# Attention scores in halves, and other orders of work in a state-space block

## What was changed

Each call of `scores` makes one half (two heads) instead of all four. The first half of the next pair's first sequence runs between the two down projections of the stage before; the second sequence's halves stand between the products within a chunk. Each half is masked by a call of its own, and a new semaphore `within_mm` frees `gs` for the next mask. On VectorE the keys come before the addition of the mixer, and the normalisation of pair k+2 is split around the second feed. On ScalarE `kc` is copied before the squares of the second half of h, the scalings of the quantised branch move among the gates, and its SiLU moves into the front. One of four transposes of the keys is left out, since nothing reads its chunk. In the prologue memsets go first, and the keys and queries come before the second convolution.

```diff
-            def scores(k, b):
+            def scores(k, b, c_):
...
                 if cur:
-                    scores(k, 0)
+                    scores(k, 0, 1)
                     if has_n:
                         pe.wait_ge(dt_ready, n + 1)
...
                     outputs_within(k, 0, 0)
+                    scores(k, 1, 0)
                     outputs_within(k, 0, 1)
+                    scores(k, 1, 1)
...
                     outputs_from_state(k, 0, 1)
-                    scores(k, 1)
...
                         normalised_to_features(k, W0[:, SEQ * b:SEQ * b + SEQ], b)
-                    quantised_branch(k, par, 1)
...
                     gate_up(k, W2, 0, 1)
+                    quantised_branch(k, par, 1)
...
+                pe.wait_ge(kc_ready, n + 1)
+                pe.wait_ge(qc_ready, 3 * (n + 1))
+                pe.wait_ge(sz_ready, 2 * n + 2)
                 if cur:
                     pe.wait_ge(ff_ready, 3 * k + 3)
-                    for b in range(BP):
-                        down(k, b)
+                    down(k, 0)
+                scores(n, 0, 0)
+                if cur:
+                    down(k, 1)
...
+                if has_n:
+                    evacuate_kc(n)
                 if cur and has_n:
                     squares(k, 1)
                     norm_of_h(k, slice(0, NT), NT, k + 1)
                 if has_n:
-                    evacuate_kc(n)
-                    if cur:
-                        scale_quantised(k, par, 0)
                     evacuate_qc(n, W2 if cur else W0)
...
-                    scale_quantised(k, par, 1)
                     last_tap(n, 1, nxt)
...
                     silu_u(0)
-                if cur and not has_n:
+                if cur:
                     scale_quantised(k, par, 0)
...
                     gate(2)
+                if cur and has_n:
+                    scale_quantised(k, par, 1)
...
-                    front(k + 2, par, z_last)
+                    front(k + 2, par, z_last, silu_g if cur else lambda: None)
...
+                    keys(W0)
+                    queries(W0)
                     convolve(n, nxt, 1, W2)
-                if has_n:
...
+                if cur:
+                    mask_scores(k, 0, 1)
+                    advance_state(k, 0)
+                    if has_n:
+                        guard_squares()
+                        sum_decays()
+                    mask_scores(k, 1, 0)
+                    if has_n:
+                        half_angles()
+                    mask_scores(k, 1, 1)
+                    add_skip(k, par, 0)
+                    gate_outputs(k, par, 0)
+                    advance_state(k, 1)
...
                 if cur and has_n:
+                    key_steps()
+                    keys(W2)
+                    add_mixer(k, par, 0)
+                    queries(W2)
                     add_mixer(k, par, 1)
...
                 if cur and has_norm(k):
-                    normalise(k + 2, par)
+                    normalise(k + 2, par, range(NT // 2))
                 if cur:
                     feed(1)
+                if cur and has_norm(k):
+                    normalise(k + 2, par, range(NT // 2, NT))
...
                     add_down(k, 0)
+                if has_n:
+                    mask_scores(n, 0, 0)
```

More of the change, by code:

```diff
@@ L143, in build @@
         rho = sb("rho", [P, BP, DH, CB - 1])
-        keT = sb("keT", [P, CB, P])
+        keT = sb("keT", [P, CB - 1, P])
         gs = sb("gs", [P, NH, SEQ])
@@ L182, in build @@
             "kc_ready qd_ready qa_ready qc_ready q0_ready ke_ready")
-        (keT_mm, keT_ready, g_mm, gs_ready, ku_mm, state, o_mm, skip_added, yg_ready, out_mm, h_ready,
+        (keT_mm, keT_ready, g_mm, gs_ready, within_mm, ku_mm, state, o_mm, skip_added, yg_ready, out_mm, h_ready,
          h_sq, h_ln, h_rstd, hn_ready, hnT_mm, hnT_ready, gu_mm, gsilu, ff_ready, down_mm,
          gq_mm, g_scaled, g_wscaled, g_bias, g_ready, s_ready, sg_done, res_ready) = sems(
-            "keT_mm keT_ready g_mm gs_ready ku_mm state o_mm skip_added yg_ready out_mm h_ready "
+            "keT_mm keT_ready g_mm gs_ready within_mm ku_mm state o_mm skip_added yg_ready out_mm h_ready "
             "h_sq h_ln h_rstd hn_ready hnT_mm hnT_ready gu_mm gsilu ff_ready down_mm "
@@ L295, in stage @@
                 n = k + 1
-                if has_norm(k):
+                if has_cur(k) and has_norm(k):
                     norm_factors(k + 2)
@@ L315, in stage @@
                     nc.gpsimd.tensor_scalar(rx[:, :, MID:OWN], rx[:, :, MID:OWN], 0.0, None, ALU.min).then_inc(block_diff, 1)
+                    if not has_cur(k):
+                        norm_factors(k + 2)
                     blocks = "p c (k t) -> p c k t"
@@ L432, in keys_to_tokens @@
             def keys_to_tokens(k, b):
-                for j in range(CB):
+                for j in range(CB - 1):
                     i_ = transpose(Y[:, P * j:P * j + P], ke[:, CB * b + j, :], ident)
                 i_.then_inc(keT_mm, 1)
-            def scores(k, b):
[L440 to L451, removed]
+            def scores(k, b, c_):
+                W = (W1, W2)[c_]
+                last = [None, None]
+                for j in range(CB):
+                    for i in range(NSUB):
+                        s0 = SUB * i
+                        for e in range(2):
+                            r = slice(32 * (2 * c_ + e), 32 * (2 * c_ + e) + 32)
+                            last[e] = mm(W[s0:s0 + SUB, SEQ * e + P * j + s0:SEQ * e + P * j + P],
+                                         kc[r, CB * b + j, s0:s0 + SUB], qc[r, CB * b + j, i, s0:], start=True, stop=True)
+                last[0].then_inc(g_mm, 1)
+                last[1].then_inc(g_mm, 1)
             def state_terms(k, b):
@@ L475, in outputs_within @@
                         hh = 2 * c_ + e
-                        mm(W0[DH * e:DH * e + DH, SEQ * c_ + P * j:SEQ * c_ + P * j + P],
-                           uT[:, CB * b + j, DH * hh:DH * hh + DH], gs[:, hh, P * j:P * j + P], start=(j == 0),
-                           stop=(j == 0), skip_group_check=True)
+                        i_ = mm(W0[DH * e:DH * e + DH, SEQ * c_ + P * j:SEQ * c_ + P * j + P],
+                                uT[:, CB * b + j, DH * hh:DH * hh + DH], gs[:, hh, P * j:P * j + P], start=(j == 0),
+                                stop=(j == 0), skip_group_check=True)
+                i_.then_inc(within_mm, 1)
             def outputs_from_state(k, b, c_):
@@ L581, in stage @@
                     project(W2, win[:, DI + P:2 * DI], nxt, u_mm)
-                if cur:
-                    pe.wait_ge(kc_ready, k + 1)
-                    pe.wait_ge(qc_ready, 3 * (k + 1))
-                    pe.wait_ge(sz_ready, 2 * k + 2)
                 if has_n:
@@ L721, in evacuate_keys @@
                 reused(act, ku_mm, 2 * k + b)
-                A(keT[:], chunks(Y[:]), ACT.Copy).then_inc(keT_ready, 1)
+                A(keT[:], chunks(Y[:, 0:P * (CB - 1)]), ACT.Copy).then_inc(keT_ready, 1)
             def evacuate_u(n, half, W):
@@ L792, in last_tap, with front @@
                   scale=c(C_CW + TAPS * c_ + TAPS - 1)).then_inc(u_tap, 1)
-            def front(m, par, between):
+            def front(m, par, between, beside):
                 for b in range(BP):
@@ L802, in front @@
                 A(bc[:], Y[:, TAPS - 1:TAPS - 1 + BCW], ACT.Identity, bias=c(C_BCB), scale=c(C_BCW + TAPS - 1)).then_inc(bc_tap, 1)
+                beside()
                 act.wait_ge(bc_conv, 3 * m + 3)
@@ L822, in stage @@
                     act.preload_act_table_set("silu_and_others")
-                    front(n, nxt, lambda: None)
+                    front(n, nxt, lambda: None, lambda: None)
                 if has_n:
-                    if not cur:
-                        last_tap(n, 0, nxt)
                     act.wait_ge(dt_ready, n + 1)
@@ L837, in stage @@
                     A(sr[:], sr[:], ACT.Exp, scale=-1.0).then_inc(sr_steps, 1)
+                    if not cur:
+                        last_tap(n, 0, nxt)
                     for i, (fn, arg) in enumerate(((ACT.Ln, {}), (ACT.Exp, {"scale": 0.5}), (ACT.Ln, {"bias": tiny[:]}),
@@ L927, in stage @@
                     evacuate_u(n, 0, W1)
+                if cur and not has_n:
+                    scale_quantised(k, par, 1)
                 if cur:
                     gate(2)
+                if cur and has_n:
+                    scale_quantised(k, par, 1)
                 if has_n:
@@ L935, in stage @@
                     evacuate_keys(n, 0)
-                if cur:
-                    silu_g()
                 if has_norm(k):
-                    front(k + 2, par, z_last)
+                    front(k + 2, par, z_last, silu_g if cur else lambda: None)
                 elif has_n:
                     z_last()
+                    silu_g()
+                else:
+                    silu_g()
             stages(act, stage)
```

(83 more changed lines are left out.)

## The program it belongs to

```python
xn = layernorm(x)
z, xBC, dt_raw = split(rms(xn) @ in_proj_w.T)
u, B, C = split(silu(conv4(xBC)))          # B, C are normalised per token
dt = softplus(dt_raw + dt_bias)
for t:                                     # oscillator state, 4 heads x 64 x 16
    S = 1 / (1 + dt**2 * A)
    w = S * (w - dt * A * y + dt * B * u); y = y + dt * w; o = y . C
h = xn + ((o + D * u) * silu(z)) @ out_proj_w.T
h = h + (silu(rms(h) @ gate_w.T) * (rms(h) @ up_w.T)) @ down_w.T
g = silu(quantised_linear(xn))             # int8 weights, one scale per token
out = x + h * g
```

## Where the time went without the edit

| what | value |
|---|---|
| time, median of 3 runs | 543.46 us (543.35 to 545.13) |
| profiled execution | 544.04 us, span 542.2 us |
| granted TensorE clock, mean | 0.951 of full speed |
| TensorE matmul busy | 450.9 us, 83% |
| VectorE busy | 388.6 us, 72% |
| ScalarE busy | 326.8 us, 60% |
| GpSimd busy | 209.3 us, 39% |
| chain that ended last | TensorE 43%, VectorE 34%, issue 11%, ScalarE 7% |
| one stage, start of down to start of down | 309.08 to 370.57 us, 61.5 us |

### Its profile

One profiled execution on the slowest core, in us unless ns is written; L12 is line 12 of the kernel. 1 busy time (PEld: TensorE's weight loads), 2 busy tenths in 40 slices (PEclk: granted clock), 3 DMA queues, 4 the chain that ended last, 5 costly groups with the idle time before them and its releaser, 6 DMA issues.

```text
span 542.2 us, 12594 instructions
## 1 busy us (share of the span) xinstructions
PE 450.9 (83%) x5136; PEld 290.3 (54%) x5136; DVE 388.6 (72%) x659; ACT 326.8 (60%) x591; POOL 209.3 (39%) x202
## 2 busy tenths in 40 slices
PE   0735688999898989897989989899889998898795
PEld 0312375448644666446844577347654486457644
DVE  5889288778869778775878779697788589635522
ACT  1662885866575765864477666758468575950261
POOL 4141720907245260906218080533509060723006
PEclk9956999999899989998899998999899999999899
DMA  6020000013001020012000120010200020002001
GB/s 208 18 77 0 2 4 1 1 40 80 2 1 39 1 81 1 1 40 79 5 1 0 40 80 2 0 40 20 61 1 1 1 81 1 1 1 79 3 0 39
DMA packets 26437, 15.37 MB, mean 28 GB/s; under 512 B 1040, under 2 KB 25872, under 8 KB 26384
## 3 DMA queue, kind: packets, MB, share of 16 engines
q1 hardware_dynamic: 26384, 14.60, 9.4%
HBM read 10.40 MB, written 4.19 MB: 27 GB/s over the span
## 4 chain that ended last, share of the span: by engine, by line
PE 43%; DVE 34%; issue 11%; ACT 7%; POOL 2%; DMA 1%; DVEq 0%; POOLq 0%; ACTq 0%
DVE u L1000 9%; PE W L536 8%; PE W L362 7%; PE W L448 5%; PE W L476 5%; PE W L513 5%; DVE xn L964 3%; DVE ff L1108 3%; DVE gs L1012 2%; DVE u L1030 2%; PE W L488 2%; DVE th L1152 2%; DVE u L1040 2%; DVE h L1048 2%; DVE qq L1190 2%
## 5 line engine op out<-in xcount | busy, mean ns | idle before, releaser
L513 PE MATMUL W<-hnT,wgu 128*128 128x512 f32 (+1 forms) x192 | 91.2, 606 | 11.7 <-DVE u L1000 4.8
L1000 DVE SCALAR_TENSOR_TENSOR u<-W,col,u 128x1018 f32<-128x1018 f32 (+2 forms) x48 | 60.8, 1278 | 21.9 <-ACT u L791 20.7
L322 POOL TENSOR_TENSOR ke<-kc,rt 128x1024 f32<-128x1024 f32 x8 | 16.2, 2020 | 143.6 <-ACT kc L779 143.6
L362 PE MATMUL W<-xrT,win 128*128 128x512 f32 x128 | 62.6, 603 | 6.4 <-ACT kc L779 6.4
L350 POOL TENSOR_TENSOR g<-g,h 128x512 f32<-128x512 f32 x16 | 22.5, 1403 | 113.3 <-DVE h L1054 113.3
L513 PEld LDWEIGHTS W<-hnT,wgu 128*128 128x128 f32 (+1 forms) x192 | 32.2, 180 | 63.2 <-issue 26.7
L1012 DVE TENSOR_TENSOR gs<-W,row 128x1024 f32<-128x1024 f32 x32 | 38.3, 1221 | 23.0 <-PE W L448 22.1
L536 PEld LDWEIGHTS W<-wd,ff 128*128 128x128 f32 (+1 forms) x384 | 43.6, 191 | 6.3 <-issue 5.3
L536 PE MATMUL W<-wd,ff 128*128 128x128 f32 (+1 forms) x384 | 44.9, 276 | 0.1
L448 PE MATMUL W<-qcb,kc 32*32 32x64 f32 (+3 forms) x2048 | 34.3, 242 | 12.4 <-issue 12.3
L476 PE MATMUL W<-gs,uT 128*64 128x128 f32 x512 | 40.4, 308 | 2.4 <-DVE gs L1012 2.2
(11 more groups left out here) (153 smaller groups left out, 999.1 us busy)
## 6 DMA issues: line engine op xcount, KB each, us to landing
xa<-in_x SPq DMA_DIRECT2D x8, 512.0 KB, 3.7
xf<-in_x SPq DMA_DIRECT2D x8, 512.0 KB, 4.7
out<-res SPq DMA_DIRECT2D x16, 256.0 KB, 2.7
row<-in_rows SPq DMA_DIRECT2D x1, 576.0 KB, 5.4
row<-in_rows SPq DMA_DIRECT2D x1, 384.0 KB, 4.4
wgu<-in_w_gu SPq DMA_DIRECT2D x1, 352.0 KB, 5.6
win<-in_w_in SPq DMA_DIRECT2D x1, 272.0 KB, 4.6
wd<-in_w_down SPq DMA_DIRECT2D x1, 192.0 KB, 5.6
```

The source lines that it names most:

```text
L362: return mm(W[:, SEQ * b:SEQ * b + SEQ], w, xrT[:, par, b, TAPS - 1:], start=True, stop=True)
L513: return mm(W[0:w, SEQ * b:SEQ * b + SEQ], wgu[:, which, P * f:P * f + w], hnT[:, SEQ * b:SEQ * b + SEQ], start=True, stop=True)
L1000: V.scalar_tensor_tensor(uv, W[:].rearrange("p (b t) -> p b t", b=BP)[:, :, 0:SEQ - sh], c(C_CW + TAPS * c_ + i), uv, ALU.mult, ALU.add).t ...
```

## A guess before measuring

No engine was taken as full: a chain through TensorE, VectorE and ScalarE bounds each 61.5 us stage. 543.5 less 15 (six stages at 2.5) less 3 for the prologue gives about 526 us, 513 to 541 in 8 of 10 cases.

## Measured

Faster: a run takes 2.7% less time than it did.

The changed kernel takes 531.36 us (median of 4 runs, 527.05 to 535.16); the kernel before took 544.30 us in the same comparison (543.35 to 547.00). The ratio is 0.973, with a 95% interval of 0.967 to 0.978: 2.7% faster. The forecast was 526 us, 513 to 541. Ratios leave out slow runs, here the slowest of the four, which is also the one that was profiled (535.16 us, span 533.3 us, granted clock 0.931 against 0.946 in the two fastest), so stages are compared rather than spans.

A forecast was written before the change was run, and what follows sets the result against it.

The forecast's parts named there:

- The copy of kc before the norm of h: Stage's second half, ScalarE: kc copied first lets the projection of u follow the spread of the queries; 1.0 us a stage.
- Half of the normalisation behind the second feed: Stage's second half, VectorE: takes four tiles, 1.10 us a stage, from ahead of the last gate/up product.
- The scalings among the gates: ScalarE, slower case: two moved scalings (1.14 us each) delay every feed by 2.3 us; slower by over 0.3% given 0.11.
- The scores in halves: Stage's first half: TensorE reaches the second sequence's products some 3 us earlier; 0.4 us of that kept.
- the rival forecast: Scalings and moved scores (1.14 us) make each stage lose 3.4, gain 2.5: about 546 us; slower by over 0.3% given 0.11.
- The prologue: Before the stages: keys go ahead of the convolution (3.90 us), for which TensorE waited 7.61 us; 3 us gained.

The follow-up runs named there:

- another kernel with the same code up to there: The changed kernel with only the normalisation of eight tiles put back whole ahead of the second feed: 534.11 us, beside 545.42 for the kernel before.

## Looking back

### Why the prediction was right in sum and wrong in its parts

The main cause of the gain is the new order of a stage's second half. With that order put back and everything else of the change kept, the kernel took 548.33 us, 1.1% more than the kernel before in the same comparison, and a stage 63.8 instead of 60.1 us. (A stage is measured from one projection of u to the next, as the median of six; before the change it was 61.4 us.)

1. *The copy of kc before the norm of h, priced at 1.0 us a stage: right, and undersized.* With this copy alone put back a stage took 61.6 us instead of 60.1, and TensorE waited 1.46 us for it. The 0.94 us read in the trace before was only the part that was bare there. The rest comes with another part of the change, VectorE's keys ahead of the mixer's addition: TensorE's spread of the queries ended 2.64 us after the start of the second such addition before (340.61 to 343.25) and 2.12 with the copy put back (343.30 to 345.42), so TensorE is ready 0.52 us sooner and would wait that much longer for a copy that stands behind the norm of h. That is read from the traces; no run undoes VectorE's order alone.

2. *Half of the normalisation behind the second feed, priced at 1.1 us: wrong.* With the eight tiles put back whole the stage stayed at 60.1 us. The step that failed took the tiles' time as time on TensorE's path; they were on the chain of waits in the trace before, but with the rest of the change in place TensorE does not wait for them. What shortened them was another part of the change: the scalings of the quantised branch moved later, with them GpSimd's multiplications, and the eight tiles fell from 3.39 us beside that work to 2.13 us without it.

3. *The scalings among the gates, named as the strongest way to a slower kernel: it did not come about.* They, the later SiLU of g and the later second product of the quantised branch are what remains of the 3.7 us after the copy of kc (1.5) and the division (0.0): some 2.2 us a stage to the good. They had no run of their own, so this is a difference, and which of them gives it is not shown. The traces show half of it in place: from the projection of u to down it is 26.2 us with the whole second half put back (356.99 to 383.19), but 25.1 us with either kc (346.88 to 371.93) or the normalisation (339.63 to 364.68) put back alone, as in the changed kernel. The other 1.1 us lie between down and the next projection.

4. *The scores in halves, of which 0.4 us a stage was kept: wrong in sign.* With the scores and masks put back a stage took 58.4 us instead of 60.1, and the kernel 525.24 us: the halves cost 1.7 us, nearer to the rival forecast, in which the moved scores cost their own 1.14 us, than to a gain of 0.4. On TensorE the halves did what was expected of them: its idle time in "issue" ahead of the scores fell from 12.3 to 1.8 us over the whole run. The prediction also saw the price, the second down projection later and GpSimd's decays behind it, but counted it against the arctangent only and let TensorE keep a rest. The failed step is that GpSimd's delay also reached TensorE: the decays hold ScalarE's queue, the copy of the keys stands behind them there, and TensorE, freed by the halves, waited 2.78 us for that copy. This was shown by a square of four kernels: with the norm factors moved behind the decays on GpSimd, a stage takes 55.7 us with halves and 58.7 without; with the factors first, 60.1 and 58.4. The same move is worth 4.4 us with halves and nothing without them. The changed kernel's own trace says the same. Four of its stages have the wait, of 2.78 to 2.86 us; the stage without norm factors has none (its product with the keys, at 443.81 us, starts without one), and the length that ends in it is 55.6 us. Two more have none either, the first stage and the one with the jump, where TensorE itself is late at the lower clock.

```profile
443.81 0.54 PE L463 MATMUL X<-uT,keT 128*32 128x64 f32 x24
```

5. *The prologue, 3 us: right, and undersized.* With the prologue put back the first projection of u came 4.5 us later (99.24 against 94.70 us), and the ratio to the kernel before was 0.989 instead of 0.973. More was there to be had. The changed trace spreads the keys at 38.94 us instead of 46.85, 7.9 us sooner, yet its first projection of u is only 0.5 us before that of the old kernel. Its timeline, 36 to 66 us:

```profile
44.39 7.83 DVE L971 TENSOR_SCALAR xn<-xa,mv,st 128x128 f32<-128x128 f32 x8
...
58.32 1.65 DVE L960 BATCH_NORM_STATS2 bst<-xa 128x6 f32<-128x128 f32 x8 [3.27 <-DMA xa<-in_x]
...
63.20 1.19 PE L589 MATMUL Y<-bcs,row 128*128 128x256 f32 x2 [5.13 <-ACT bcs L812]
```

Here the normalisation, now behind the second convolution, ends at 52.2 us; only then can the third pair be loaded over its input; VectorE's statistics wait 3.27 us for that load, the small convolution stands behind them in the same queue, and TensorE waits 5.13 us. Part of this is the load itself, which took some 6 us here (52.25 to 58.32) and 3.9 us in another kernel with the same code up to there; that one waits 2.91 us and has its first projection of u at 92.27 us. So the 4.5 us of the prologue are known to some 2.4 us only. The first projection also has the first half of a stage ahead of it, where the halves lose: with the scores put back it came at 92.75 us. Other orders were not tried there.

The sum came out near the measurement in part by luck. The prediction took 2.5 us off each stage: 2.1 for kc and the division, 0.4 for the halves. Measured, all of the change but the halves takes 3.0 us off (61.4 to 58.4) and the halves give 1.7 back: 1.3 us a stage, half of what was forecast. What kc and the scalings gave beyond their price covered part of what the halves lost, and the prologue gave more than its 3 us. Six times 1.3 is 8 us where 15 were forecast; the two profiled runs differ by 8.9 us in all, the medians by 12.9 (544.30 - 531.36).

The parts do not add up to the whole. Put back one at a time, the second half is worth 3.8% of the time before, the prologue 1.6% and the halves -1.4%; that is 4.0%, and the whole change measured 2.7%. The other 1.3%, some 7 us, lies in how the parts meet or in orders that had no run (VectorE's keys ahead of the mixer's addition, the transpose left out), and stays open.

### What to carry to other kernels

Before you free one engine, follow the engine that will be waited for next through its own in-order queue: 5 us of small norm factors ahead of the decays on GpSimd turned a gain of 3.0 us a stage into a loss of 1.7. A change that bundles many orders can be faster for parts that its name doesn't mention, so put back one part at a time, and where two parts may meet in one queue run all four corners. A copy that releases the bottleneck engine goes ahead of work that this engine does not wait for yet.

### What the runs showed of the hardware that was not expected

**VectorE's normalisation runs slower beside GpSimd.** The same eight tiles took 3.39 us with a GpSimd multiplication beside them (the old second half put back, 369.08 us) and 2.13 us with GpSimd idle (the normalisation alone put back whole, 351.73 us). In the changed prologue, where GpSimd forms the queries from 45.5 to 52.1 us, they took 7.83 us (44.39 to 52.2). The Trainium skill, "SBUF — State Buffer", section "SBUF: two separate sides", says that on the engines' side VectorE and GpSimd alone contend, for a shared pair of ports that one of them holds for a whole instruction, and that only some of VectorE's instructions take the pair. These traces agree in that the slow tiles lie beside GpSimd's work; no run here takes that work away alone, and none shows that these tiles take the pair.

**The granted clock fell behind TensorE's waits, and with halves it stayed low for longer at the loop's jump.** The stretches of the changed kernel (us, busy time and instructions of the engines, granted clock, DMA share and GB/s):

```profile
60.00:81.00 21.00, 17.53 (x325) 13.47 (x325) 15.25 (x31) 12.55 (x20) 8.66 (x12) 0.51 0.01 2
...
252.00:269.00 17.00, 16.59 (x312) 13.23 (x314) 9.56 (x16) 6.31 (x10) 5.74 (x10) 0.51 0.13 36
326.00:330.00 4.00, 3.50 (x44) 3.00 (x45) 1.96 (x4) 2.65 (x5) 0.58 (x2) 0.58 0.00 0
```

The first lies around and after TensorE's wait of 5.13 us in the prologue, the second after waits of 2.69 and 1.80 us at the jump back of the loop, the third after the 2.78 us for the keys. In all three most of the stretch ran at the lower of the two levels, 1.2 GHz; a product of keys and queries took 1.92 us at 64.3 us against 1.06 us at 57.0. The waits at the jump are not new, the kernel before has 2.45 and 1.39 us there; but its clock was low from 253 to 260 us only (0.55) and back at 0.99 from 260 to 285, where the changed kernel's stayed at 0.51 from 252 to 269. The stage with the jump lies 7.2 us above the median of the changed kernel (67.3 against 60.1) and 6.2 above that of the kernel with the factors late (61.9 against 55.7), but 3.7 before the change (65.1 against 61.4) and 2.8 with the scores put back (61.2 against 58.4). The Trainium skill, "TensorE: Matmul & The Clock Gate", Part 1, says that half rate is the default and activity releases it. The falls after waits agree with that; that the clock stayed low from 252 to 269 us, with TensorE busy for 16.59 of the 17.00 us, does not follow from it, and no run here shows the reason.
